# Scaling the attention probabilities on ScalarE and VectorE instead of GpSimd

## The edit

The 32 scalings leave GpSimd's queue. ScalarE scales the even head's rows (an activation with a copy and a scale per row) between the exponentials of step i and the evictions of step i - 3, and VectorE scales the odd head's rows between the two weighings. The semaphore that told TensorE of scaled rows becomes two, one for each head.

```diff
-        weighed, inverted, normed = sem("weighed"), sem("inverted"), sem("normed")
+        weighed, inverted = sem("weighed"), sem("inverted")
+        normed = [sem(f"normed{e}") for e in range(2)]
...
-            for j in range(STEPS):
-                pool.wait_ge(inverted, j + 1)
-                for e in range(2):
-                    pool.tensor_scalar(exps_of(j, e), exps_of(j, e), inverse[:, j, e:e + 1], None, ALU.mult).then_inc(normed, 1)
...
+            def scaled(j):
+
+                act.wait_ge(inverted, j + 1)
+                act.activation(exps_of(j, 0), exps_of(j, 0), ACT.Copy, scale=inverse[:, j, 0:1]).then_inc(normed[0], 1)
...
                     counts_turned(1, 2 * i)
                     counts_turned(1, 2 * i + 1)
+                if 2 <= i < STEPS + 2:
+                    scaled(i - 2)
                 j = i - LAG
...
+            def scale(j):
+
+                dve.wait_ge(inverted, j + 1)
+                dve.tensor_scalar(exps_of(j, 1), exps_of(j, 1), inverse[:, j, 1:2], None, ALU.mult).then_inc(normed[1], 1)
...
                     weigh(i - 1, 0)
+                if i >= 2:
+                    scale(i - 2)
+                if 1 <= i < STEPS + 1:
                     weigh(i - 1, 1)
...
-                    pe.wait_ge(normed, 2 * j + e + 1)
+                    pe.wait_ge(normed[e], j + 1)
```

## The program it belongs to

```python
scores = jnp.einsum('ehd,ehd->eh', q[row], k[col]) * scale + bias
m = jax.ops.segment_max(scores, row, num_segments=L)
p = jnp.exp(scores - m[row])
ssum = jax.ops.segment_sum(p, row, num_segments=L)
alpha = p / ssum[row]
out = jax.ops.segment_sum(alpha[:, :, None] * v[col], row, num_segments=L)
return out.reshape(L, C) @ Wo + bo
```

## The kernel as it stood

| | |
|---|---|
| time, median of 3 runs | 646.9 us (644.02 to 647.59) |
| the profiled execution: its time, its span | 646.4 us, 644.7 us |
| mean granted clock of TensorE | 0.938 |
| TensorE matmuls busy | 547.7 us (85%) |
| VectorE busy | 299.5 us (46%) |
| ScalarE busy | 200.5 us (31%) |
| GpSimd busy | 312.3 us (48%), of which 60.5 us are the scalings of line 464, with 33.7 us of waiting ahead of them |
| in the chain of waits, on line 464 | 3% of the span |

### Profiler output for the unedited kernel

How to read it: one execution, slowest core, us unless ns; L and a number is a source line. 1 busy time by engine, 2 the same in 40 slices (tenths; PEclk the granted TensorE clock), 3 DMA queues, 4 the chain that set the end, 5 groups by cost and what they waited for, 6 DMA issues and landing times.

```text
span 644.7 us, 6683 instructions
## 1 busy us (share of the span) xinstructions
PE 547.7 (85%) x2023; PEld 251.8 (39%) x2023; DVE 299.5 (46%) x744; ACT 200.5 (31%) x448; POOL 312.3 (48%) x243
## 2 busy tenths in 40 slices
PE   3767888984566799999987877988999999999996
PEld 1112222221111465555543333437844444444442
DVE  7982863005500398998985554637013300430033
ACT  0223111000000897788625544426211111001200
POOL 9477777777571899999915867800000000000000
PEclk9867999999787899999997878997999999999999
DMA  8995999999799700000000301870000000000001
GB/s 312 408 415 181 386 401 384 404 398 395 270 404 420 288 1 2 1 1 2 1 2 0 131 1 61 274 236 17 1 0 1 0 0 1 0 1 0 1 16 49
DMA packets 25586, 94.50 MB, mean 147 GB/s; under 512 B 4176, under 2 KB 6608, under 8 KB 18768
## 3 DMA queue, kind: packets, MB, share of 16 engines
q1 hardware_dynamic: 20880, 89.63, 36.3%
q0 software_dynamic: 4384, 4.43, 2.0%
q10 hardware_dynamic: 288, 0.03, 0.0%
HBM read 84.41 MB, written 9.67 MB: 146 GB/s over the span
## 4 chain that ended last, share of the span: by engine, by line
PE 65%; DMA 16%; DVE 9%; ACT 3%; POOL 3%; issue 2%; another core or an unknown queue 1%; SPq 0%; DVEq 0%; ACTq 0%
PE ps L918 31%; PE ps L1029 16%; DMA ring<-whole 12%; PE ps L940 5%; PE ps L1117 4%; POOL pool_mem L464 3%; DMA ring<-left 3%; PE ps L1074 2%; PE ps L1039 2%; DVE dense L808 2%; DVE dense L775 1%; DVE dense L660 1%; PE ps L1062 1%; DVE neg_max L822 1%; PE ps L1043 1%
## 5 line engine op out<-in xcount | busy, mean ns | idle before, releaser
L445 POOL DMA_INDIRECT edge_rows<-pool_mem x128 | 124.6, 973 | 52.7 <-issue 44.0
L808 DVE TENSOR_TENSOR dense<-ps,dense 128x160 f32 x384 | 103.1, 320 | 56.9 <-PE ps L1029 55.3
L940 PE MATMUL ps<-ring,wrows 128*32 128x512 f32 x576 | 93.4, 703 | 34.4 <-DMA ring<-whole 29.6
L291 POOL TENSOR_TENSOR ring<-pool_mem 128x1280 f32<-128x1280 f32 x48 | 110.5, 2333 | 18.0 <-PE ps L940 17.0
L1029 PE MATMUL ps<-ring,pool_mem 128*128 128x320 f32 x384 | 113.0, 447 | 6.0 <-ACT pool_mem L551 3.8
L1029 PEld LDWEIGHTS ps<-ring,pool_mem 128*128 128x128 f32 x384 | 67.2, 191 | 52.2 <-DVE dense L808 27.7
L918 PE MATMUL ps<-dense,qk 128*128 128x512 f32 x192 | 83.1, 592 | 0.0
L464 POOL TENSOR_SCALAR pool_mem<-pool_mem,inverse 128x512 f32<-128x512 f32 x32 | 60.5, 1905 | 33.7 <-DVE inverse L834 33.7
L542 ACT ACTIVATE ring<-iota_f,pool_mem 128x128 f32<-128x128 f32 x192 | 61.2, 390 | 1.6
L940 PEld LDWEIGHTS ps<-ring,wrows 128*32 128x32 f32 x576 | 18.2, 118 | 99.4 <-issue 36.7
L918 PEld LDWEIGHTS ps<-dense,qk 128*128 128x128 f32 x192 | 36.2, 190 | 44.0 <-issue 44.0
(11 more groups left out here) (144 smaller groups left out, 523.0 us busy)
## 6 DMA issues: line engine op xcount, KB each, us to landing
ring<-whole SPq DMA_DIRECT2D x48, 1024.0 KB, 8.9
ring<-left SPq DMA_DIRECT2D x16, 768.0 KB
w_rows<-wrows SPq DMA_DIRECT2D x16, 256.0 KB, 8.1
dense<-w_rows SPq DMA_DIRECT2D x16, 256.0 KB
edge_rows<-dense POOLq DMA_DIRECT2D x2, 1296.0 KB, 10.6
pool_mem<-edge_rows SPq DMA_DIRECT2D x1, 2160.0 KB, 12.6
edge_rows<-pool_mem POOLq DMA_INDIRECT x128
dense<-w SPq DMA_DIRECT2D x4, 512.0 KB, 5.3
```

The costliest lines, as they stand in the source:

```text
L291: eng.tensor_tensor(batch_of(rhs, b).rearrange("p s (a r) -> p s a r", r=BIN), edges[:, own, 1:1 + NM].unsqueeze(3).to_broadcast([P, BATCH ...
L445: pool.indirect_dma_start(out=edge_rows, out_offset=bass.IndirectOffsetOnAxis(ap=edge_idx[:, j:j + 1], axis=0), in_=fields[:, j, :], in_of ...
L808: dve.tensor_tensor(to, got[:, own], to, ALU.add).then_inc(added, 1)
L940: last = mm(ps[32 * q:32 * q + 32, 4 + bank, :], att_blk[:, layer, v].rearrange("p t i -> p (t i)"), ring[:, k, block * C:(block + 1) * C] ...
```

## Expected

The prediction took a loop through GpSimd to bound the attention; without it, 13 x 3.5 + 2 x 3.6 = 52.7 us against 60.3 saves 7.6 us, taken as 9. It forecast 638 us, range 633 to 642.

## Measured

Run time went down by 1.4%.

The kernel after the change takes 637.75 us (median of 4 runs, 633.61 to 638.82) against 646.03 us before (4 runs); the ratio is 0.9858 with a 95% interval of 0.9815 to 0.9901. The profiled execution took 637.04 us, its span is 635.3 us (before 644.7), the mean granted clock 0.94 (before 0.938).

The account below looks back on a forecast made before the run.

Parts of the forecast that it names:

- The main cause: Attention loop: two GpSimd scalings, about 4.9 us together per pair of heads, stand in the chain of waits.
- the sum: Attention, 13 steps: 13 x 3.5 + 2 x 3.6 = 52.7 us against 60.3, 7.6 us saved.
- the lower clock: Attention: after waiting for GpSimd, TensorE runs the next transposes and scores partly at the lower clock; no size given.
- VectorE sets a step of about 3.5 us: Attention step after the change: minima 1.23, weighings 1.40, accumulators 0.16, reciprocal 0.16 and scaling 0.55 us on VectorE.
- the other loop in the same sum: Attention loop through TensorE, minima, exponentials, scaling and evictions: about 6.6 us over two steps, 3.3 us a step.
- The saving in the loop: Attention loop: 7.6 us saved, nearer 9 with some value-product slack hidden and shorter operations; 9 us taken.
- The value products: Attention loop: a pair's value products, 3.65 us, still stand in it at two of the 13 steps.
- The stages behind the attention keep their lengths: After the attention: the later stages keep their lengths and only move forward.
- The way to the slower side: Attention: operations serial within one step, about 5.0 us, make 13 steps 65 us, kernel 652 us; slower: 0.03.

## Looking back

### Why the prediction was right, and where its sum was not

**The forecast and the main cause.** 638 us were forecast, in a range of 633 to 642, and 637.75 us were measured. The main cause is the one named: GpSimd scaled the two heads of a step one behind the other, 4.5 to 4.9 us together, and these lay in the loop that sets the time of the attention: in the chain of waits one such pair stood in four of the six rounds of two steps from step 2 to step 14, and value products in the other two. Taking them out shortened 13 steps from 63.62 to 49.28 us. The proof that two in a row were the trouble, and not the engine as such: with one head put back on GpSimd, which then took 2.4 us for each scaling, the 13 steps took 49.45 us and the kernel 637.77 us.

**The gain has two parts, and the sum did not separate them.** The wait itself was one; the other was TensorE's clock behind it. Before the change the granted clock in the attention was 0.81, after it 1.00. With useless transposes put into TensorE's waits, GpSimd keeping all its scalings, the clock was 1.00, the 13 steps took 56.99 us and the kernel 641.3 us, 0.9895 (0.9839 to 0.9951) of the kernel before, which took 648.24 us beside it. So at least 6.6 of the 14.3 us were the lower clock, and up to 7.7 us (56.99 - 49.28) the wait alone. The prediction had mentioned the lower clock, but gave it no number: it set the steps before, as measured, against steps after that were priced at the upper clock, so that the clock's share was in the difference unnamed. The Trainium skill, "TensorE: Matmul & The Clock Gate", section "HAM oscillation — how this bites in real kernels", describes a kernel whose TensorE starts each tile at the lower clock because it has waited for a transfer; the trace agrees on the pattern, with an engine in the transfer's place: 0.66 us of work in 2.50 us, then 3.1 us at 0.50.

**The step that failed: "VectorE sets a step of about 3.5 us".** The durations of VectorE's instructions were added up, but they overlap: in the trace of the kernel after a weighing begins 0.40 us after a scaling of 0.48 us began. Where nothing held it, VectorE's minima followed one another every 2.82 us after the change, and with the second scaling added to it every 3.2 us. What set the step was the other loop in the same sum, through TensorE, VectorE's minima and ScalarE's exponentials, scaling and evictions: it was put at about 6.6 us for two steps (its terms add up to 6.5) and measured 6.51. With both scalings on VectorE the 13 steps took 48.60 us, not longer, where a step set by VectorE would have grown by 0.48 us, 6.2 us in 13 steps. (That kernel took 631.8 us, but most of its distance from the kernel after lies in parts of its profile that the edit does not touch.)

**The saving in the loop was undersized, 9 us against 14.3.** The sum gave 60.3 - 52.7 = 7.6 us, and 1.4 us were added by judgement. Of the 6.7 us that the sum lacked, 3.4 are the steps after, put at 52.7 us and measured at 49.28: with the 3.3 us a step of the other loop the same sum gives 50.1. The other 3.3 are a slip in reading: the reduction that begins at 402.53 us is that of step 14, so the 60.3 us held 12 steps of 5.03 us, not 13 of 4.64, and 13 took 63.62 us. The value products were sized rightly: two steps with them took 10.47 us, 3.96 us above the 6.51 without, where 3.6 was taken.

**"The stages behind the attention keep their lengths": nearly, and the stage's start did not.** From the minima of step 15 to the feed-forward it took 1.1 us more; 0.6 us of it is the new scaling on ScalarE, which stands ahead of the evictions that the third value product waits for (exponentials to product 2.29 us before, 2.90 after). The other 0.5 us come from where the stretch is cut: the minima of step 15 begin 2.82 us after those of step 14 now, 3.30 before, and the product waits for the exponentials of step 14. And the attention's first three steps took 11.4 us instead of 8.4, at a granted clock of 0.73 instead of 1.00. With idle transposes put into TensorE's last wait ahead of the attention, they took 8.4 us at 1.00, and the kernel 634.53 us. So the right total came partly from two errors against each other: 14.3 us saved in place of 9, less 4.9 us that the sum had not seen (3.0 at the start, 1.1 behind, 0.9 in the rest, which the change does not touch). That they left the forecast within 1 us is luck.

**The way to the slower side did not come.** It took scores, minima, exponentials, scaling and evictions for one serial step of about 5.0 us, whose terms add up to 5.4. They are serial, but one round of them spans two steps: the chain after the change passes through the minima of every second step, 6.51 us apart where no value products stand between them.

**Open.** Why the clock was low at the attention's start in two of the five profiles without added work there, though TensorE's program up to there is the same, was not found. The difference of 3 us may be part of the spread of a few us between executions, but only one execution of each kernel has a trace, so that is not shown.

### What to carry to other kernels

When the matmuls behind a wait of TensorE run at the lower clock, price both: the wait, and the matmuls behind it; here the clock was worth at least 6.6 us and the wait at most 7.7. Before moving work off a slow engine entirely, look at how much of it stands in a row inside the loop: moving one of two scalings brought the whole gain of moving both to two engines. And take an engine's time per step from start to start where nothing holds it, not from the sum of its durations.

### What the runs showed of the hardware

GpSimd's scaling of 128x512 float32 has no one price. The instances before the change (minimum, median, maximum ns):

```profile
L464 POOL TENSOR_SCALAR pool_mem<-pool_mem,inverse x32: 1557/1752/2491, 343.6 to 416.6; 128x512 f32<-128x512 f32 x32
```

The long ones ran beside VectorE's weighings, which read two operands from SBUF; the one at 399.86 us, where VectorE was idle, took 1.56 us. One weighing beside them took 1.09 us instead of 0.67 (the kernel before, in order of time):

```profile
356.54 0.67 DVE L828 CUSTOM_DVE_ANT_0 pool_mem<-pool_mem,dense 128x512 f32<-128x512 f32 x1
...
357.14 1.09 DVE L828 CUSTOM_DVE_ANT_0 pool_mem<-pool_mem,dense 128x512 f32<-128x512 f32 x1
```

The Trainium skill, "SBUF — State Buffer", section "SBUF: two separate sides", says that GpSimd and a VectorE instruction with two SBUF inputs take turns at one shared pair of ports, each for a whole instruction. The trace agrees that each lengthens the other, but not that a turn lasts a whole instruction: the scaling beside these two weighings ran from 356.48 to 358.57 us, the first weighing took its usual 0.67 us within that time, and the second ended 0.3 us before the scaling did.

```profile
356.48 2.09 POOL L464 TENSOR_SCALAR pool_mem<-pool_mem,inverse 128x512 f32<-128x512 f32 x1
```

For VectorE the effect was small: the weighing's mean went from 0.70 us before the change to 0.68 after. For GpSimd it was not: a pair of scalings in the chain took up to 4.93 us, where two of 1.56 us would be 3.1, which leaves an estimated 1.8 us of such a wait to the weighings beside it; no run here took them away to show it.

The stages ahead of the attention, with the same program, ended between 331.87 us (both heads on VectorE) and 336.15 us (one head on GpSimd) in the profiles. A single profile's total can't carry a difference of 2 us; the stretch in question can.
